# One gather in eight of the last layer fetched by TensorE with a one-hot over all nodes

### What is the reference?

```python
h = jnp.maximum(_layernorm(x, axis=-1), 0.0)
# L3
msg = jax.nn.relu(x[src] + edge_attr)          # x is h here
aggr = jax.ops.segment_sum(msg, dst, num_segments=x.shape[0])
h = x + aggr
h = jax.nn.relu(h @ W1 + b1)
mean = jnp.mean(h, axis=0)
var = jnp.var(h, axis=0)
h = (h - mean) * jax.lax.rsqrt(var + BN_EPS) * gamma + beta
return h @ W2 + b2
```

### What was edited?

Of the last step of each odd group the rows aren't gathered. Its 128 source numbers are written, for all 55 pairs of groups, to DRAM and read back as one row on all partitions (`picked_src`). VectorE compares the row of a pair with the node number of each partition and window, over 128x3200, which gives a one-hot over all nodes; TensorE multiplies its 25 blocks with the 25 windows of `h` into a bank of PSUM, and ScalarE copies the result to where the gather would have put it. The 25 matmuls of a pair are issued in two halves, each ahead of the sums of one group. A selection is made two pairs ahead, the fetch one pair ahead. The four one-hots of a group are made by one tensor_tensor in place of four tensor_scalar. Some semaphores of the first stage get names that both uses share.

```diff
+PAIRS_E = NG // 2
+BPAIRS = UNROLL // 2
+PICK = 2 * U - 1
+        sel_home = [bufA, bufB, bufA, bufB, bufC]
+        def by_pool(j):
+            return U - j % 2
@@ SyncE
+                if r == AFTER_TABLES + 10:
+                    sp.wait_ge(sem("params_ready"), 5)
+                    sp.dma_start(edge_src[:, :], edge_src_rows[:, :]).then_inc(sem("edge_src_out"), 16)
...
             for w in range(NW):
                 load_sums(NW + w, sem("a2_made"), w - 1 if w >= RAWS else 0)
+                if w == RAWS - 1:
+                    sp.wait_ge(sem("edge_src_out"), 16)
+                    sp.dma_start(picked_src, edge_src.rearrange("i e -> (i e)").partition_broadcast(P)).then_inc(sem("edge_src_in"), 16)
@@ GpSimd
-                    for u in range(U):
+                    for u in range(U if phase == 0 else by_pool(j)):
                         i = j % RING * U + u
                         pool.indirect_dma_start(gath[:, i, 0:width], None, table[:, :],
@@ VectorE
+            def select_rows(pair, home):
+                row = picked_src[:, bass.DynSlice(pair * P, P)]
+                v.tensor_tensor(sel_home[home].rearrange("p (b e) -> p b e", b=NW), row.unsqueeze(1).to_broadcast([P, NW, P]),
+                                node_of[:, :].unsqueeze(2).to_broadcast([P, NW, P]), ALU.is_equal).then_inc(sem("selectors_made"), 1)
+            v.wait_ge(sem("edge_src_in"), 16)
+            for i in range(2):
+                select_rows(i, i)
...
-                make_onehot(onehot[:, j % RING, :], g, sem("e_onehot"))
-                v.wait_ge(sem(f"gathered{j % RING}"), all_gathered(1, k, j))
+                v.tensor_tensor(onehot[:, j % RING, :].rearrange("p (u c) -> p u c", u=U), iota_node[:, :].unsqueeze(1).to_broadcast([P, U, P]),
+                                dloc[:, bass.DynSlice(g * U, U)].unsqueeze(2).to_broadcast([P, U, P]), ALU.is_equal).then_inc(sem("e_onehot"), 1)
+                if j % 2:
+                    v.wait_ge(sem("selection_copied"), ROUNDS + pair_of(k, j) + 1)
+                v.wait_ge(sem(f"gathered{j % RING}"), edges_gathered(k, j))
                 v.wait_ge(sem(f"ring_in{j % RING}"), BODIES * 16 + slot_uses(k, j) * 16 * U)
                 v.tensor_tensor(ring[j % RING], ring[j % RING], gath_lo[j % RING], ALU.add).then_inc(sem("e_added"), 1)
+                ahead = j // 2 + 2
+                if j % 2 and not (last and ahead >= BPAIRS):
+                    v.wait_ge(sem("selected"), ROUNDS + pair_of(k, j) + 1)
+                    select_rows(pair_of(k, j) + 2, ahead % BPAIRS)
@@ ScalarE
+                if j % 2 == 0:
+                    a.wait_ge(sem("selected"), ROUNDS + pair_of(k, j) + 1)
+                    a.activation(gath_lo[(j + 1) % RING][:, U - 1, :], ps[:, B7:B7 + D], ACT.Copy).then_inc(sem("selection_copied"), 1)
@@ TensorE
+            HALF_BLOCKS = [range(0, NW // 2), range(NW // 2, NW)]
+            def pick(pair, home, blocks):
+                if blocks[0] == 0:
+                    pe.wait_ge(sem("selectors_made"), ROUNDS + pair + 1)
+                    pe.wait_ge(sem("selection_copied"), ROUNDS + pair)
+                for b in blocks:
+                    i = pe.matmul(ps[:, B7:B7 + D], sel_home[home][:, b * P:(b + 1) * P], h[:, b, :], start=b == 0, stop=b == NW - 1)
+                if blocks[-1] == NW - 1:
+                    i.then_inc(sem("selected"), 1)
+            def sum_edges(k, j, first, last):
+                g = k * UNROLL + j
+                ahead = j // 2 + 1
+                if not (last and ahead >= BPAIRS):
+                    pick(pair_of(k, j) + 1, ahead % BPAIRS, HALF_BLOCKS[j % 2])
+                pe.wait_ge(sem("e_onehot"), g + 1)
+                pe.wait_ge(sem("e_relu"), g + 1)
...
+            for blocks in HALF_BLOCKS:
+                pick(0, 0, blocks)
+            over_edge_groups(pe, sum_edges)
```

More of the change, by code:

```diff
@@ L131, in gnn_kernel @@
         sums_rows = nc.dram_tensor("sums_rows", [ROUNDS * P, UW], U16, kind="Internal").ap()
+        edge_src = nc.dram_tensor("edge_src", [PAIRS_E, P], U16, kind="Internal").ap()
         h3_rows = nc.dram_tensor("h3_rows", [NPAD, D], F32, kind="Internal").ap()
@@ L230, in gnn_kernel @@
         sums_row = sb("sums_row", [1, NU], I32)
+        node_of = sb("node_of", [P, NW])
+        edge_src_rows = sb("edge_src_rows", [PAIRS_E, P], U16)
         fine_idx = score[:, 0:FS].bitcast(F16).rearrange("p (s k) -> p s k", k=2)
@@ L241, in gnn_kernel @@
         assert FROM + NSH * PS // 2 <= LINE
+        picked_src = score[:, 0:PAIRS_E * P // 2].bitcast(U16)
+        sel_home = [bufA, bufB, bufA, bufB, bufC]
         gath_u16 = gath[:, :, :].rearrange("p a b -> p (a b)").bitcast(U16)
@@ L345, in over_groups, with over_edge_groups, pair_of, edges_gathered @@
                     halfway()
+        def over_edge_groups(eng, body):
+            for j in range(UNROLL):
+                body(0, j, True, False)
+            with eng.Fori(1, BODIES - 1) as k:
+                for j in range(UNROLL):
+                    body(k, j, False, False)
+            for j in range(UNROLL):
+                body(BODIES - 1, j, False, True)
+        def pair_of(k, j):
+            return k * BPAIRS + j // 2
+        def by_pool(j):
+            return U - j % 2
+        def edges_gathered(k, j):
+            per_body = by_pool(0) + by_pool(1)
+            here = by_pool(j) if j < RING else per_body
+            return (NG // RING) * 16 * U + (k * per_body + here) * 16
         def odd_groups(k, j):
@@ L375, in gnn_kernel @@
         FIRST_LOADS = INDEX_LOADS + 16 * 2
-        CONSTS = 19
+        CONSTS = 20
         def sort_tiles(eng, half, body):
@@ L477, in _ @@
             for r in range(ROUNDS):
-                sp.wait_ge(sem("sums_copied"), r + 1)
+                sp.wait_ge(sem("selection_copied"), r + 1)
                 sp.dma_start(sums_rows[r * P:(r + 1) * P, :], stage_u16[r % STAGES_U]).then_inc(sem(f"sums_stored{r % STAGES_U}"), 16)
+                if r == AFTER_TABLES + 10:
+                    sp.wait_ge(sem("params_ready"), 5)
+                    sp.dma_start(edge_src[:, :], edge_src_rows[:, :]).then_inc(sem("edge_src_out"), 16)
                 w, past = divmod(r - 1 - LATEST, WROUNDS)
@@ L574, in _ @@
             pool.iota(tile_id, [[P, NC5]], base=0, channel_multiplier=1, **imp).then_inc(sem("consts"), 1)
+            pool.iota(node_of[:, :], [[P, NW]], base=0, channel_multiplier=1, **imp).then_inc(sem("consts"), 1)
             pool.iota(window_no[:, :], [[1, NW]], base=0, channel_multiplier=0, **imp).then_inc(sem("consts"), 1)
@@ L659, in by_node @@
                                             bass.IndirectOffsetOnAxis(ap=slot_row[:, w:w + 1], axis=0)).then_inc(picked, 16)
-            pool.wait_ge(sem("params_ready"), 4)
+            pool.wait_ge(sem("params_ready"), 5)
             pool.tensor_tensor(h[:, :, :], h[:, :, :], rows[:, 0:1, :].to_broadcast([P, NW, D]), ALU.add).then_inc(sem("biases_in"), 1)
@@ L964, in rows_evacuated @@
                     v.tensor_copy(rows[:, 3 * i:3 * i + 3, :].rearrange("p r f -> p (r f)"), ps[:, (4 + i) * BANK:(4 + i) * BANK + 3 * D]).then_inc(sem("params_ready"), 1)
+                v.tensor_copy(edge_src_rows[:, :], ps[0:PAIRS_E, B7:B7 + P]).then_inc(sem("params_ready"), 1)
             def first_norm(p):
@@ L1027, in _ @@
                 if r >= PAIRS:
-                    v.wait_ge(sem("rounds"), r + 1 - PAIRS)
+                    v.wait_ge(sem("selected"), r + 1 - PAIRS)
                 onehots_of(lanes16[r % PAIRS], P, fine_src, r)
-                onehots_of(places16[r % PAIRS], GW, fine_idx, r).then_inc(sem("pairs_made"), 1)
+                onehots_of(places16[r % PAIRS], GW, fine_idx, r).then_inc(sem("selectors_made"), 1)
                 beside_round(r)
@@ L1385, in _, with add_edges @@
             v.tensor_tensor(x[:, :, :], x[:, :, :], rows[:, 8:9, :].to_broadcast([P, NW, D]), ALU.add).then_inc(sem("x_b2"), 1)
-            def add_edges(k, j, first):
+            def select_rows(pair, home):
[5 more added lines that the diff above has]
+                select_rows(i, i)
+            def add_edges(k, j, first, last):
                 g = k * UNROLL + j
@@ L1390, in add_edges @@
                     hold(v, sem("e_summed"), g + 1 - RING, "v")
-                make_onehot(onehot[:, j % RING, :], g, sem("e_onehot"))
-                v.wait_ge(sem(f"gathered{j % RING}"), all_gathered(1, k, j))
+                v.tensor_tensor(onehot[:, j % RING, :].rearrange("p (u c) -> p u c", u=U), iota_node[:, :].unsqueeze(1).to_broadcast([P, U, P]),
[3 more added lines that the diff above has]
+                v.wait_ge(sem(f"gathered{j % RING}"), edges_gathered(k, j))
                 v.wait_ge(sem(f"ring_in{j % RING}"), BODIES * 16 + slot_uses(k, j) * 16 * U)
                 v.tensor_tensor(ring[j % RING], ring[j % RING], gath_lo[j % RING], ALU.add).then_inc(sem("e_added"), 1)
-            over_groups(v, add_edges)
+                ahead = j // 2 + 2
```

(42 more changed lines are left out.)

### Where does the old version spend its time?

How to read it: one execution, slowest core, us unless ns; L and a number is a source line. 1 busy time by engine, 2 the same in 40 slices (tenths; PEclk the granted TensorE clock), 3 DMA queues, 4 the chain that set the end, 5 groups by cost and what they waited for, 6 DMA issues and landing times.

```text
span 2169.2 us, 32334 instructions
## 1 busy us (share of the span) xinstructions
PE 1361.1 (63%) x8095; PEld 1147.3 (53%) x8096; DVE 1189.8 (55%) x2886; ACT 515.1 (24%) x1010; POOL 942.8 (43%) x964
## 2 busy tenths in 40 slices
PE   4554899986566666666528877589944444344445
PEld 2333788876454454545427764589933333333333
DVE  5755788856554444444588896687742233332234
ACT  1233333334111111111104875300011111111112
POOL 1000000003777777777806510100057777777773
PEclk9555899997655555555558998899955555555556
DMA  3112555523555555555514861024434333333332
GB/s 87 65 50 83 172 165 171 167 66 119 147 157 158 159 156 155 156 158 157 153 32 124 254 178 46 1 76 143 128 105 106 104 105 106 105 101 106 106 105 65
DMA packets 283027, 260.23 MB, mean 120 GB/s; under 512 B 34018, under 2 KB 260662, under 8 KB 282678
## 3 DMA queue, kind: packets, MB, share of 16 engines
q1 hardware_dynamic: 245846, 168.61, 25.6%
q0 software_dynamic: 37088, 90.44, 16.5%
HBM read 188.77 MB, written 70.15 MB: 119 GB/s over the span
## 4 chain that ended last, share of the span: by engine, by line
POOL 19%; PE 15%; issue 8%; DVE 7%; ACT 1%; POOLq 0%; DMA 0%; DVEq 0%; ACTq 0%
POOL gath L591 19%; PE ps L1965 5%; PE ps L1726 5%; DVE scratch L1192 1%; PE ps L1739 1%; PE ps L1944 1%; PE ps L1937 1%; DVE stat L698 1%; DVE qkv L417 0%; DVE key L1183 0%; PE ps L1928 0%; PE ps L1612 0%; DVE score L1192 0%; PE ps L1656 0%; DVE mv L701 0%
## 5 line engine op out<-in xcount | busy, mean ns | idle before, releaser
L591 POOL DMA_INDIRECT gath<-qv_rows,idx_stage x440 | 425.2, 966 | 641.0 <-DMA qv_rows<-qkv 507.3
L591 POOL DMA_INDIRECT gath<-h_rows,idx_stage x440 | 419.2, 953 | 357.9 <-DMA h_rows<-h 224.1
L1726 PE MATMUL ps<-onehot,gath 128*128 128x128 f32 x880 | 227.8, 441 | 329.3 <-DVE onehot L720 220.5
L1726 PEld LDWEIGHTS ps<-onehot,gath 128*128 128x128 f32 x880 | 195.9, 328 | 361.8 <-issue 361.8
L1394 DVE TENSOR_TENSOR gath<-gath 128x512 f32<-128x512 f32 x110 | 77.3, 702 | 389.1 <-DMA gath<-h_rows,idx_stage 389.1
L1875 PE MATMUL ps<-qkv,hT 128*128 x880 | 221.6, 432 | 83.8 <-ACT hT L1510 83.5
L720 DVE TENSOR_SCALAR onehot<-iota_node,dloc 128x128 f32<-128x128 f32 x1124 | 251.9, 295 | 19.3 <-PE ps L1726 17.0
L1875 PEld LDWEIGHTS ps<-qkv,hT 128*128 128x128 f32 x880 | 191.1, 320 | 124.7 <-issue 124.4
L1161 DVE TENSOR_TENSOR hT<-ps,gath 128x512 f32<-128x512 f32 x110 | 76.1, 692 | 270.6 <-issue 203.3
L1612 PE MATMUL ps<-ident,onehot 128*128 128x128 f32 x444 | 120.7, 426 | 125.8 <-DVE onehot L720 125.8
L1487 ACT ACTIVATE qkv<-ps 128x800 uint16 x152 | 127.2, 837 | 266.7 <-PE ps L1805 266.7
(11 more groups left out here) (295 smaller groups left out, 1702.0 us busy)
## 6 DMA issues: line engine op xcount, KB each, us to landing
gath<-sums_rows SPq DMA_DIRECT2D x200, 200.0 KB, 2.9
sums_rows<-qkv SPq DMA_DIRECT2D x152, 200.0 KB, 1.9
v_park<-gath SPq DMA_DIRECT2D x110, 256.0 KB, 3.2
gath<-v_park SPq DMA_DIRECT2D x110, 256.0 KB, 3.9
gath<-in_edge_attr SPq DMA_DIRECT2D x440, 64.0 KB
gath<-qv_rows,idx_stage POOLq DMA_INDIRECT x440
gath<-h_rows,idx_stage POOLq DMA_INDIRECT x440
qv_rows<-qkv SPq DMA_DIRECT2D x5, 640.0 KB, 3.5
```

The costliest lines, as they stand in the source:

```text
L591: pool.indirect_dma_start(gath[:, i, 0:width], None, table[:, :], bass.IndirectOffsetOnAxis(ap=idx_stage[:, j // RING, i:i + 1], axis=0)). ...
L1726: i = pe.matmul(acc[:, bass.DynSlice(at[u], P)], m if by_feature else o, o if by_feature else m, start=False, stop=False, skip_group_check ...
```

### What were the times without the change?

| | before |
|---|---|
| time, median of 3 runs (us) | 2173.46 (2172.95 to 2174.35) |
| profiled execution, its own time / its span (us) | 2171.2 / 2169.2 |
| TensorE matmul busy | 1361.1 us, 63% |
| VectorE busy | 1189.8 us, 55% |
| ScalarE busy | 515.1 us, 24% |
| GpSimd busy | 942.8 us, 43% |
| mean granted TensorE clock | 0.67 |
| gathers of the last layer, first and last start (us) | 1586.4 and 2138.5, 440 of them |

### What was predicted before the run?

The prediction took GpSimd's gathers to bound the last layer, with TensorE closest behind: 2173.5 - 68.6 us for 55 gathers saved, plus some 5 us at the start, gives 2110 us, range 2099 to 2140.

### Did it help?

Run time went up by 4.0%.

The changed kernel takes 2259.51 us (median of 4 runs, 2256.53 to 2260.26), against 2173.2 us for the kernel before on the same chip (4 runs, 2170.17 to 2174.35). The ratio is 1.0398, with a 95% interval of 1.0384 to 1.0411: slower by 86 us.

The account below looks back on a forecast made before the run.

Parts of the forecast that it names:

- The pace of GpSimd: Last layer: GpSimd's gathers start every 1.25 us and set the pace; one fewer in each of 55 pairs saves 68.6 us.
- TensorE and its clock: Last layer: 33 matmuls take 7.5 us, 86% of a pair; clock to rise from 0.50 soon after first pairs.
- a clock that isn't held: Last layer: TensorE at half clock for half of the pairs, 138 us more, 2310 us; chance of slower 0.11.
- the step that failed: Last layer: VectorE's work for a pair takes 3.5 + 4 x 0.7 = 6.3 us, under 8.74, selections two pairs ahead.
- One-hots by one operation: Last layer, VectorE: the one-hots of a group made by one operation cost about 0.7 us instead of 0.87.

### Why was the prediction wrong?

**The main cause.** The changed kernel has VectorE compare, once in each pair of groups, over 128x3200 with both inputs in SBUF (the selection, 3.48 us). While it does so, a gather of GpSimd that began after it doesn't finish. In each of the 55 pairs one gather took about 3.8 us instead of 0.94, and ended 0.8 us after the selection. The mean of a gather went from 953 to 1357 ns: 385 x 0.404 = 155.5 us lost, 154.3 us of it by those 55 gathers. The 55 gathers saved gave 68.6 us. The difference, 86.9 us, is the measured slowdown but for the 1.5 us by which the stage starts later (the spans differ by 88.4 us). With nothing changed but the node numbers moved to PSUM, so that one input is left in SBUF, the kernel took 2110.9 us instead of 2259.5. With the 55 selections made, but all steps gathered and nothing fetched by TensorE, it took 2320.1 us. Both ran on another chip, where the kernel before took 2186.6 us instead of 2173.2: a difference far smaller than either effect.

The Trainium skill has the rule, in the page "SBUF — State Buffer", section "Who interferes with whom": a VectorE instruction with two SBUF inputs contends with a GpSimd instruction that reads SBUF. The traces agree with it for a gather, which reads its indices from SBUF: 3.81 us beside a selection with two inputs in SBUF, 0.94 us beside one with one of them in PSUM. That it is the reading of the indices that waits was not tested. The same section infers that a tensor_tensor does not hold up the making of descriptors; for these gathers the measurement differs, and decides.

**The pace of GpSimd: right.** The forecast took 1.25 us for each gather saved, 68.6 us in all, and GpSimd as the engine that sets the pace. It still does: with the node numbers in PSUM the 385 gathers started 1.28 us apart on average. That this kernel came to 2110.9 us, where the forecast was 2110, is in part luck: on its chip the kernel before took 2186.6 us, so the gain there was 75.7 us, where the forecast had 63.5.

**TensorE and its clock: right.** The forecast was 86% busy and a clock that rises from 0.50. Measured were 0.90 to 0.93 at 73 to 76% busy in the changed kernel, where a pair takes 11.6 us and not 8.74, and 1.00 at 85 to 87% with the numbers in PSUM. The rival that the forecast held for the strongest, a clock that isn't held (2310 us), didn't happen; the time went that way for another reason. Its price was also too low for its own terms: pairs of 17 and of 8.74 us in equal parts take 12.9 us on average, not 12.5, which gives about 2333 us.

**VectorE: the step that failed.** The prediction said that VectorE's work for a pair takes 6.3 us, "under 8.74, and selections are made two pairs ahead", and counted it as off the path. The length of a selection was right (3.48 us measured). What was wrong is the silent premise that work of an engine with time to spare costs the others nothing. Freeing GpSimd of a gather of 1.25 us was paid for with an operation that stops it for 2.8 us.

The trace of the kernel before had it already. The selection was priced by an addition over 128x3200, also with both inputs in SBUF, which began at 1584.35 us, took 3.48 us and so ended at 1587.83. The first gather of the layer began in it:

```profile
1586.36 2.34 POOL L591 DMA_INDIRECT gath<-h_rows,idx_stage  x1 [224.13 <-DMA h_rows<-h]
```

The gather ends at 1588.70, 0.87 us after the addition. It could be read as the cost of a first gather. But the timelines of the second layer, VectorE's and GpSimd's, tell the two apart:

```profile
516.51 3.49 DVE L1079 TENSOR_TENSOR scratch<-qkv 128x3200 f32<-128x3200 f32 x1 [5.46 <-ACT qkv L1505]
520.04 3.49 DVE L1081 TENSOR_REDUCE score_loop<-scratch 128x200 f32<-128x3200 f32 x1
```

```profile
516.90 3.95 POOL L591 DMA_INDIRECT gath<-qv_rows,idx_stage  x1 [0.30 <-issue]
521.15 0.94 POOL L591 DMA_INDIRECT gath<-qv_rows,idx_stage  x1 [0.30 <-issue]
522.40 0.94 POOL L591 DMA_INDIRECT gath<-qv_rows,idx_stage  x1 [0.30 <-issue]
```

The product of two SBUF operands holds a gather until 520.85, that is 0.85 us after its end at 520.00. The reduction behind it, with one input and of the same length, lets two pass at 0.94 us. One gather of 3.95 us among others of 0.94 was the row to follow up.

**One-hots by one operation.** The four one-hots of a group made by one operation were priced at some 0.2 us saved a group, on an engine that waits, so at nothing on the path. Put alone into the kernel before, they made no difference (ratio 0.9997, 0.9979 to 1.0016).

### What carries over to other kernels?

Before work is moved to an idle VectorE, look at what GpSimd does at that time: a gather that comes into a long operation with two inputs in SBUF doesn't finish before it is over. Put one input into PSUM (here worth 149 us, give or take the 13 us between the two chips) or, where that isn't possible, cut the operation into short ones (107 us). When median and mean of a group of equal instructions differ, find the few long ones and see what lies over them.

### What did the runs show of the hardware that was not expected?

The hold depends on who comes first, to some hundredths of a microsecond. In the trace of before an addition of 0.76 us began 0.03 us ahead of a gather (1810.62 and 1810.65) and the gather took 0.94 us; it was the addition that took longer, 0.76 us where most take 0.69. With the one-hots changed alone, an addition of 0.69 us that began 0.09 us ahead (1902.56 and 1902.65) held the gather to 1.42 us. In the last layer of all six traces a gather that began up to 0.03 us after an addition was never held, one that began 0.06 us or more after it and well before its end always was, and between them both occur. So even the short additions of the kernel before are a few hundredths of a microsecond from costing 0.5 us a gather, and the moment is set by when the gathered rows land. That may be why the same kernel took 2173 us on one chip and 2187 us on another, but no run isolates it.

The hold lasts for a single instruction: with the selection made as five back-to-back pieces of about 0.8 us, a gather that came into a piece lost 0.2 us on average, and no wait or gap in VectorE's program was needed for it.

TensorE at full clock did the added 25 matmuls of a pair at almost no cost to GpSimd, which with the node numbers in PSUM waited for another engine for 4.3 us in the whole layer: the granted clock went from 0.50 to 1.00 when TensorE's busy share went from 41 to 86%.
